# Embedding with stationary weights and a transpose back; weights rounded late; filler rows early; last scaling two images behind

### Which function is being tuned?

```python
def _L0_tok_ref(img, w, b, patch_size):          # x: 32 images, 3 x 224 x 224
    ...
    patches = patches.transpose(0, 2, 4, 1, 3, 5).reshape(B, S, C * p * p)   # 32 x 196 x 768
    out = jnp.einsum('bsk,ek->bse', patches, w) + b                          # w: 128 x 768

h = _L0_tok_ref(x, L0_tok_w, L0_tok_b, 16)
h = jnp.concatenate([h, txt], axis=1)                                        # 273 tokens per image
h = h + _L0_attn_ref(_layernorm(h, axis=-1), ...)
h = h + _L0_ffn_ref(_layernorm(h, axis=-1), ...)
# in _L0_ffn_ref:
xn = layer_norm(x, ln_g, ln_b)
top_p, top_i = jax.lax.top_k(probs, TOP_K)
h = jax.nn.gelu(jnp.einsum('bsd,edh->bseh', xn, W1) + b1)
o = jnp.einsum('bseh,ehd->bsed', h, W2) + b2
combined = jnp.einsum('bskd,bsk->bsd', sel, conf)
return layer_norm(x + combined, out_g, out_b)
```

### Which lines change?

- The embedding keeps the weights stationary and moves the 196 patches of an image (6 matmuls with 196 columns, in two parts), where the patches were stationary (12 matmuls with 128 columns, in three parts). The product lies turned, so ScalarE copies it out of PSUM and TensorE transposes it back in two pieces.
- The two halves of `W1` are scaled and split in the steps behind the last image (`first_weights` in steps 32 and 33), where they were split inside step 0. The raw `W1` lies meanwhile in the place of `W2`, so the load of `W2` (2 MB) moves from the start to behind this split.
- The filler rows of the experts' regions are written from step 32 on, from a count that lacks the last three images, with 9 blocks of 128 rows for each expert where there were 2; the scatters of the last three images wait for them.
- In the last stage scaling runs two images behind (one before), the gain three (two), output and store four (three and two); results are loaded 4 images ahead (6); the kept rows of the first four images are loaded before the wait for the last scatters.

```diff
-REGION = B * N + TT
+REGION = B * N + 2 * TT
+LEFT = 3
+TAIL = -(-(LEFT * N + TT) // 128)
...
-        stage = turned[:, half:half + NE * FH].rearrange("p (a n) -> p a n", a=2)
+        stage = w2s[:].rearrange("p (a n) -> p a n", a=2)
...
+            def fill_tails():
+                sp.wait_ge(S["tables_loaded"], 32)
+                sp.wait_ge(S["ends_ready"], 1)
+                _, ends = nc.values_load_multi_w_load_instructions(basu[0:1, :], engines=[sp.engine], min_val=0,
+                                                                   max_val=DUMMY - TAIL * 128)
+                for row, count in [*((end, TAIL) for end in ends), (DUMMY, TH)]:
+                    sp.dma_start(routed[bass.ds(row, count * 128), :].rearrange("(h p) c -> p h c", h=count),
+                                 tailt[:].unsqueeze(1).broadcast_to([128, count, ROW])).then_inc(S["tails"], 16)
             def step(i, par):
+                if last_steps(i) and i == B:
+                    fill_tails()
...
+            sp.wait_ge(S["weights_rounded"], 2)
+            sp.wait_ge(S["b1_kept"], 1)
+            sp.dma_start(w2s[:], w2).then_inc(S["w2_loaded"], 16)
...
+            for k in range(4):
+                load_kept(k, k)
...
-            slots(sp, B, [(6, load_image), (-2, store)], ring=UE)
+            slots(sp, B, [(4, load_image), (-4, store)], ring=UE)
...
+                    if isinstance(j, int) and j >= B - LEFT:
+                        pool.wait_ge(S["tails"], 16 * (NE + 1))
...
-            slots(pool, B, [(-2, gain3), (0, norm3)], ring=UE)
+            slots(pool, B, [(-3, gain3), (0, norm3)], ring=UE)
...
+            def embedded(b):
+                act.wait_ge(S["tokT_ps"], b + 1)
+                if not below(b, 1):
+                    act.wait_ge(S["tok_ps"], b)
+                nc.scalar.copy(tokT[:], PS[:, MA, 0:NPATCH]).then_inc(S["tokT_sb"], 1)
...
+                    if u == 5 and here(i + 2):
+                        embedded(i + 2)
...
-            slots(act, B, [(0, normed3), (-1, scale3)], ring=UE)
+            slots(act, B, [(0, normed3), (-2, scale3)], ring=UE)
...
+                    if u == 4 and below(i, B) and i == B - 1:
+                        dve.wait_ge(S["pos_read"], B - LEFT)
+                        v.tensor_copy(basu[:], base[0:1, :]).then_inc(S["ends_ready"], 1)
...
-                    if u in (3, 5) and below(i, 1) and i == 0:
-                        first_weights(u // 4)
+                    if u == 4 and last_steps(i) and i < B + 2:
+                        first_weights(i - B)
...
-            slots(dve, B, [(3, stats_back), (0, sum3), (-3, output), (0, stats3)], ring=UE)
+            slots(dve, B, [(3, stats_back), (0, sum3), (-4, output), (0, stats3)], ring=UE)
...
-                each = 2 * QP // 3
-                for t, q in [(n // QP, n % QP) for n in range(part * each, (part + 1) * each)]:
-                    last = mm(PS[0:R, MA, t * D:(t + 1) * D], xt[:, p, q, t * R:(t + 1) * R],
-                              wtok[:, q, :], start=(q == 0), stop=(q == QP - 1))
-                if part == 2:
-                    last.then_inc(S["tok_ps"], 1)
+                for q in range(part * QP // 2, (part + 1) * QP // 2):
+                    last = mm(PS[:, MA, 0:NPATCH], wtok[:, q, :], xt[:, p, q, :], start=(q == 0), stop=(q == QP - 1))
+                if part == 1:
+                    last.then_inc(S["tokT_ps"], 1)
+
+            def tok_rows(b):
+                pe.wait_ge(S["tokT_sb"], b + 1)
+                for t in range(2):
+                    last = tr(PS[0:R, MA, (2 + t) * D:(3 + t) * D], tokT[:, t * R:(t + 1) * R], idn[:])
+                last.then_inc(S["tok_ps"], 1)
...
-                    if u in (3, 4, 5) and here(i + 2):
+                    if u in (3, 4) and here(i + 2):
                         tok(i + 2, par, u - 3)
+                    if u == 5 and here(i + 2):
+                        tok_rows(i + 2)
```

More of the change, by code:

```diff
@@ L129, in early_fusion_kernel @@
         TA = turned[:].rearrange("p (u g b n) -> p u g b n", u=2, g=NG, b=NB)
-        stage = turned[:, half:half + NE * FH].rearrange("p (a n) -> p a n", a=2)
+        stage = w2s[:].rearrange("p (a n) -> p a n", a=2)
         arena = sb("arena", [128, HP * IMG])
         xt = arena[:, 0:2 * QP * NPATCH].rearrange("p (u q n) -> p u q n", u=2, q=QP)
+        tokT = sb("tokT", [D, NPATCH])
         H0 = sb("H0", [R, 2, NT, D])
@@ L232, in early_fusion_kernel @@
         acc = PS[:, ACC, 0:N]
-        names = """tok_weights qkv_weights small_weights w1_loaded w2_loaded b2_loaded setup_gpsimd w1_hi bv_sum bv_cols bv_ps bout_sb
+        names = """tok_weights qkv_weights small_weights w1_loaded w2_loaded tables_loaded b2_loaded setup_gpsimd w1_hi bv_sum bv_cols bv_ps bout_sb
             weights_rounded b1_ps b1_kept x0 x1 txt_loaded kept_h swap_q swap_k swap_v v_sb vp_low vp_high
-            tok_ps xnT_ps q_ps k_ps v_ps h0 bn1 bn2 bn3 stats1 stats2 stats3 rstd1 rstd1_steps xn xnT_sb hb sin_q sin_k
+            tokT_ps tokT_sb tok_ps xnT_ps q_ps k_ps v_ps h0 bn1 bn2 bn3 stats1 stats2 stats3 rstd1 rstd1_steps xn xnT_sb hb sin_q sin_k
             rope_q rope_k q_sb k_sb q_scaled scores_ps max exp recip probs probsT av_ps attn_sb proj_ps h1
@@ L328, in load @@
                 if not below(b, 2):
-                    sp.wait_ge(S["tok_ps"], b - 1)
+                    sp.wait_ge(S["tokT_ps"], b - 1)
                 sp.dma_start(xt[:, p], x[b]).then_inc(S[f"x{p}"], 16)
@@ L381, in _ @@
             sp.dma_start(b2c, b2).then_inc(S["b2_loaded"], 16)
[L383 to L389, removed]
             sp.wait_ge(S["table_ready"], 1)
-            sp.wait_ge(S["tails"], 16 * (NE + 1))
             sp.wait_ge(S["scat0"], 48 * B)
@@ L408, in _, with load_kept @@
                              ).then_inc(S["bias_row"], 16)
+            sp.wait_ge(S["kept_h"], 16 * B)
+            def load_kept(k, p):
+                sp.dma_start(H3[p], h1_dram[k].rearrange("p (t d) -> p t d", t=NT)).then_inc(S[f"in{p}"], 16)
+            for k in range(4):
+                load_kept(k, k)
             for u in range(UP):
                 sp.wait_ge(S[f"out{u}"], 16 * TH * (TILES // UP))
-            sp.wait_ge(S["kept_h"], 16 * B)
             def load_image(k, p):
@@ L419, in load_image @@
                 sp.dma_start(res[p][0:TXT, 2], rows[NPATCH:N, :]).then_inc(S[f"in{p}"], 16)
-                sp.dma_start(H3[p], h1_dram[k].rearrange("p (t d) -> p t d", t=NT)).then_inc(S[f"in{p}"], 16)
+                if not below(k, 4):
+                    load_kept(k, p)
             def store(k, p):
@@ L640, in _ @@
                 act.dma_start(stage[:, a, :], w1[:, a * 2048:(a + 1) * 2048]).then_inc(S["w1_loaded"], 16)
-            for dst, src in ((w2s, w2), (tio, tiota), (tailt, tail)):
-                act.dma_start(dst[:], src).then_inc(S["w2_loaded"], 16)
+            for dst, src in ((tio, tiota), (tailt, tail)):
+                act.dma_start(dst[:], src).then_inc(S["tables_loaded"], 16)
             def q_scale(i, g):
@@ L814, in token_stats @@
                     dve.wait_ge(S["hb"], b - 1)
-                v.tensor_tensor(H0[:, par, 0:2, :], PS[0:R, MA, 0:2 * D].rearrange("p (t d) -> p t d", t=2),
+                v.tensor_tensor(H0[:, par, 0:2, :], PS[0:R, MA, 2 * D:4 * D].rearrange("p (t d) -> p t d", t=2),
                                 btok[:].unsqueeze(1).broadcast_to([R, 2, D]), ALU.add).then_inc(S["h0"], 1)
@@ L1035, in _ @@
             dve.wait_ge(S["pos_read"], B)
-            dve.wait_ge(S["w2_loaded"], 48)
-            v.tensor_copy(basu[:], base[0:1, :]).then_inc(S["ends_ready"], 1)
+            dve.wait_ge(S["tables_loaded"], 32)
             then(v.tensor_tensor(cnt[:], base[0:1, :], region, ALU.subtract))
@@ L1314, in _ @@
             pe.wait_ge(S["attn_sb"], B)
-            pe.wait_ge(S["w2_loaded"], 48)
+            pe.wait_ge(S["w2_loaded"], 16)
             pe.wait_ge(S["weights_rounded"], 2)
```

### Where does the old version spend its time?

The page is one execution under the profiler, slowest core; times in us unless marked ns, Lnnn a source line. Parts: engine busy times, 40 slices in busy tenths (PEclk is TensorE's granted clock), DMA queues, the critical chain, the costliest instruction groups (busy, mean ns, idle before and its releaser), DMA issues.

```text
span 1214.5 us, 28860 instructions
## 1 busy us (share of the span) xinstructions
PE 1104.3 (91%) x6698; PEld 929.3 (77%) x6699; DVE 951.1 (78%) x3144; ACT 942.4 (78%) x2816; POOL 874.0 (72%) x1537
## 2 busy tenths in 40 slices
PE   5899999999999999999999999846999999996674
PEld 4688888788888888888788888626999999993221
DVE  2888999899899989989998999965666666663665
ACT  1699999999999999999999999923555555554776
POOL 2225888888888888888888888863666666664776
PEclk8899999999999999999999999977999999998998
DMA  7222333333233332333332332123222222224663
GB/s 290 55 69 69 89 88 88 87 78 88 77 89 84 84 90 74 89 81 89 82 85 74 89 70 63 45 62 99 77 81 82 82 78 77 80 56 134 188 185 98
DMA packets 122444, 110.61 MB, mean 91 GB/s; under 512 B 19396, under 2 KB 112703, under 8 KB 122002
## 3 DMA queue, kind: packets, MB, share of 16 engines
q1 hardware_dynamic: 110656, 85.90, 27.2%
q0 software_dynamic: 11008, 19.06, 5.0%
q10 hardware_dynamic: 722, 5.03, 1.1%
HBM read 51.94 MB, written 30.64 MB: 68 GB/s over the span
## 4 chain that ended last, share of the span: by engine, by line
PE 62%; DVE 17%; issue 7%; ACT 6%; POOL 4%; DMA 2%; SPq 1%; DVEq 1%; POOLq 0%; ACTq 0%
PE PS L1203 14%; PE PS L1221 13%; PE PS L1348 11%; PE PS L1155 7%; DVE turned L871 4%; PE PS L1335 3%; DVE nmax L859 3%; PE PS L1337 3%; PE PS L1336 3%; DVE bst L801 3%; ACT E L661 2%; PE PS L1173 2%; ACT w2s L774 2%; PE PS L1323 1%; PE PS L1179 1%
## 5 line engine op out<-in xcount | busy, mean ns | idle before, releaser
L1203 PE MATMUL PS<-kT,qs 128*128 128x273 f32 x1152 | 320.7, 401 | 8.3 <-ACT E L661 5.8
L1221 PE MATMUL PS<-turned,VP 128*128 128x273 f32 x1152 | 316.0, 397 | 11.7 <-ACT oT L679 9.9
L661 ACT ACTIVATE E<-PS,nmax 128x273 f32<-128x273 f32 x576 | 277.5, 494 | 55.0 <-DVE nmax L859 53.9
L670 ACT ACTIVATE E<-E,rsum 128x273 f32<-128x273 f32 x576 | 273.3, 535 | 0.1
L1221 PEld LDWEIGHTS PS<-turned,VP 128*128 128x128 f32 x1152 | 216.8, 191 | 69.1 <-issue 21.1
L859 DVE TENSOR_REDUCE nmax<-PS 128x2 f32<-128x546 f32 x288 | 205.5, 713 | 59.5 <-PE PS L1203 52.9
L569 POOL DMA_INDIRECT dram_routed<-xr,slu x192 | 193.5, 1008 | 50.0 <-issue 49.7
L1203 PEld LDWEIGHTS PS<-kT,qs 128*128 128x128 f32 x1152 | 200.1, 191 | 37.8 <-ACT E L661 7.4
L871 DVE STREAM_TRANSPOSE turned<-E 128x576 f32<-128x576 f32 x288 | 220.9, 767 | 0.0
L611 POOL DMA_INDIRECT dram_results<-arena,du x152 | 157.1, 1034 | 63.3 <-issue 62.4
L1348 PE MATMUL PS<-w2s,VP 128*128 x1216 | 148.0, 275 | 0.0
(11 more groups left out here) (167 smaller groups left out, 2000.2 us busy)
## 6 DMA issues: line engine op xcount, KB each, us to landing
arena<-in_x SPq DMA_DIRECT2D x32, 588.0 KB
spread<-vsb SPq DMA_DIRECT2D x384, 48.0 KB
arena<-dram_routed SPq DMA_DIRECT2D x76, 144.0 KB, 2.4
swapped<-rsn SPq DMA_DIRECT2D x128, 72.0 KB, 2.0
turned<-dram_results SPq DMA_DIRECT2D x32, 196.0 KB
dram_h<-H SPq DMA_DIRECT2D x32, 147.0 KB
w1hl<-dram_h SPq DMA_DIRECT2D x32, 147.0 KB
out<-VP SPq DMA_DIRECT2D x32, 98.0 KB
```

Of the source, the lines that this page charges most:

```text
L661: nc.scalar.activation(E[:, (par * NU + u) % EB, t, 0:N], PS[:, 2 * ((par + u) % 2) + t, 0:N], ACT.Exp, bias=nmax[:, u, t:t + 1], accum_ou ...
L670: last = nc.scalar.activation(rows, rows, ACT.Copy, scale=rsum[:, u, t:t + 1])
L1203: last = mm(PS[:, 2 * ((par + u) % 2) + t, 0:N], qs[:, g, block].rearrange("p a n -> p (a n)"), kT[:, par, 0:N], start=True, stop=True)
L1221: last = mm(PS[:, ACC, 0:N], VP[:, par, m // NB, m % NB, :], TA[:, par, m // NB, m % NB, 0:N], start=(m == 0), stop=(m == 2 * NB - 1))
```

### How long did it take before?

| | before |
|---|---|
| median of three runs | 1215.42 us (1213.96 to 1222.51) |
| profiled execution, its own time | 1216.41 us |
| its span | 1214.5 us |
| TensorE matmul busy | 1104.3 us (91%) |
| VectorE busy | 951.1 us (78%) |
| ScalarE busy | 942.4 us (78%) |
| GpSimd busy | 874.0 us (72%) |
| DMA, mean | 91 GB/s |
| attention stage | from the start to about 800 us |
| tiles of the experts | about 829 to 1100 us |
| last stage | about 1107 us to the end |

### What was predicted before the run?

It took TensorE to make up most of the attention chain, VectorE pacing two fifths of each step, and GpSimd or ScalarE to set the last stage. Sum: 1215 - 8 - 6 + 2 - 13 - 1 = 1189 us, range 1180 to 1202.

### What happened to the run time?

Run time went down by 0.73%.

The kernel after takes 1211.9 us (median of 20 runs, 1206.5 to 1215.4) against 1216.6 us for the kernel before (20 runs beside it, 1213.5 to 1228.3, in two groups: 11 up to 1217.0 us and 9 from 1221.0 us). The ratio is 0.9927, with a 95% interval from 0.9903 to 0.9951: 0.5 to 1.0% faster, where 1189 us was forecast.

The account below looks back on a forecast made before the run.

Parts of the forecast that it names:

- the start: Up to the third image's embedding: VectorE's split of W1 no longer holds back the maxima, TensorE idle stretches go; 6 us saved.
- the drain: Behind the last maximum: filler issues behind the routing go, but 5.3 MB of new fillers make scatters wait; net cost 2 us.
- the steady steps: Attention stage: new embedding saves TensorE 0.43 us per image, 13 us if it always set the pace; 8 us counted.
- the last stage: Final stage: an image falls from 3.1 us to about 2.65 us, saving 13 us over some 29 images.
- early kept rows: Last stage: loading kept rows early gives 1 us more.
- a ring that carries three images in place of two: Last stage: the loop through all engines carries three images, so GpSimd or ScalarE with gaps set about 2.65 us per image.
- It ends near 800 us: Drain: new fillers, 5.3 MB at 290 GB/s, take 18 us from about 780 us; with other traffic they end near 800 us.
- TensorE's idle stretch before 52.65 us goes: Start: this 3.81 us idle stretch vanishes, and smaller ones with it, 6 us in all.
- TensorE's instructions make up most of the chain: Attention stage: the ground for pricing the embedding by TensorE's saving, 0.43 us per image, counted as 8 us.
- The rival named in the prediction: Every image: TensorE waits about 1 us for ScalarE's copy; with late drain fillers, near 1222 us; slower by over 1%: 0.03.

### Why was the prediction wrong?

The prediction had the direction right and the size wrong: 26 us forecast; measured are 4.7 us between the medians, 6.4 us between the profiled executions, and 9 us by the ratio of 0.9927. Three steps failed in the direction of the loss: the start (11.7 us worse than forecast), the drain (10.4 us worse) and the steady steps (6.0 us worse); the last stage was 10 us better than forecast, which hid part of it. Stretch by stretch:

**The main cause of the measured outcome: the last stage gave 24.0 us (forecast 13 and 1 for early kept rows), and the rest of the change gave back 17.6 us.** With the change of the last stage alone the kernel takes 1190.8 us (ratio 0.9741), with all four parts 1211.9 us; between the medians the rest costs 21.1 us. The mechanism was right, a ring that carries three images in place of two; its size was off. I had added about 0.4 us of hand-overs to an average load of 2.3 us on GpSimd and came to 2.65 us per image; measured are 2.33 us, because GpSimd's own operations (0.86 for the power, 0.82 for the gain, 0.51 for three small ones) follow one another with two gaps of 0.07 us once nothing outside holds them. That GpSimd or ScalarE would be the bound was right for both: ScalarE's work takes 2.31 us per image and fills its time. The forecast's 0.4 us of gaps is the term that was mis-sized; the measured gaps add to about 0.1 us.

**The drain, from the last maximum of scores to the first tile load: forecast +2 us, measured +12.4 us. This was the largest loss.** Without the early fillers and the late weights it took 39.4 us, with the weights late 44.3 us, with the fillers early 46.0 us, with both 52.4 us. Three causes lie in this, the first and the last shown by a run of their own, the second by a run and its timeline:

- The fillers. "It ends near 800 us" failed: they began at 787 us and not at 780, and 8 times 648 KB and 144 KB took 22.2 us, some 246 GB/s and not 290; other transfers had the rest of the 270 GB/s of that stretch. More important, I priced the waiting scatters as a small delay, although GpSimd runs in order and the norm of the last image stands behind the held scatters. With the fillers put back behind the last count the drain shortens by 8.1 us; with the weights early, the early fillers alone cost 6.0 us against the kernel before.
- The late split of W1. I gave it no term in the drain, since VectorE is idle there. But it stops GpSimd: operations of 0.2 us took 1.2 and 2.3 us beside it, and with the fillers put back the drain is still 4.3 us longer than before. The trace of the kernel before had it already, in the first image, in the timeline (start, length, engine, line, operation): an operation of GpSimd (`kT`) ran 2.36 us beside the same split, and 0.79 us elsewhere.

```profile
40.28 2.76 DVE L978 SCALAR_TENSOR_TENSOR w1hl<-turned,small,w1hl 128x2048 fp32r<-128x2048 f32 x1
41.33 2.36 POOL L482 TENSOR_TENSOR kT<-rc,swapped 128x288 f32<-128x288 f32 x1 [0.43 <-DMA swapped<-rsn]
```

- The late load of W2, 2 MB in the middle of the last scatters. I had no term for it. The last scatter of image 29 took 7.12 us to land, and the rows of the last image wait for it; with the load moved behind the last normalization the drain took 48.7 us, 3.7 us less (one profiled execution each).

**The start, up to the embedding of the third image: forecast -6 us, measured +5.7 us.** "TensorE's idle stretch before 52.65 us goes" was true, and it brought nothing, because TensorE ran the first image at half its clock instead. The stretch windows of the kernel before, from 26 us (busy us of TensorE, granted clock, DMA share, GB/s):

```profile
26.00:28.00 2.00, 0.58 (x3) 1.00 0.66 268
28.00:30.00 2.00, 1.68 (x10) 1.00 0.24 47
30.00:32.00 2.00, 2.00 (x19) 1.00 0.31 59
```

and of the kernel after:

```profile
26.00:28.00 2.00, 1.16 (x4) 1.00 0.57 220
28.00:30.00 2.00, 0.86 (x5) 0.87 0.29 74
30.00:32.00 2.00, 2.00 (x9) 0.50 0.28 74
...
48.00:50.00 2.00, 2.00 (x7) 0.51 0.00 1
50.00:52.00 2.00, 2.00 (x18) 1.00 0.00 0
```

From 30 to 50 us the granted clock is 1.00 (2.4 GHz) before and 0.50 (1.2 GHz) after: 19 records in two us against 9. The kernel before pays a shorter stretch of 0.50 later, from 54 to 60 us. Neither part of the change is the only cause. With the embedding alone put back the clock was at 0.50 from 30 to 44 us, and the third image's embedding came at 54.5 us; with the weights and fillers put back it was at 0.50 from 30 to 50 us and the embedding came at 61.9 us; with the weights alone put back it was at 0.50 only from about 29 to 32 us, and the embedding came at 53.8 us. The last two kernels are the same program up to the last image, so these 8 us are a difference between runs. Three kernels that begin with the program of the kernel after had 58.0, 60.8 and 61.1 us. How much of the 5.7 us belongs to the change is therefore open, and so is the part of the embedding and of the weights in it.

How the runs of a kernel lie can be seen from their mean granted clock. Counting runs with 0.969 or more: 6 of the 20 runs of the kernel before whose clocks are known, 4 of 4 with the last stage alone, 5 of 10 with the weights put back, 0 of 20 for the kernel after, and 0 of 4 for each of the four other experiments. With `W1` split in the first image that makes 15 of 38 runs (10 of 24 with the old embedding, 5 of 14 with the new one), and with the late split 0 of 32, whatever the embedding. That points to the late weights and not to the embedding, but it does not prove it, since the mean also counts the drain, where TensorE stood at 0.50 from 820 to 845 us in the kernel after and at 0.70 on average in the kernel before, in which the tiles had begun by then. For the same reason equal means are not equal starts, and what the change would be worth at an equal start is not shown. The Trainium skill, TensorE: Matmul & The Clock Gate, section "What's actually happening", states that the same kernel can begin with a different number of slow matmuls from run to run; the two starts of one program above, at 0.50 for 20 us and for some 3 us, agree.

**The steady steps, from the embedding of the third image to that of the last: forecast -8 us, measured -2.0 us, and even that is not the embedding's.** The sum of TensorE's work was nearly right (0.99 us per part against 0.98 forecast; 7.8 us less busy in 500 us, 0.37 us per image against 0.43). The step that failed is "TensorE's instructions make up most of the chain", taken for a price: ScalarE was busy 94% of the time there and got the copy of 0.33 us per image (95%), and the chain moved to it; TensorE idled 8.0 us more for ScalarE's copies in those 500 us. From the third image to the last, the kernel after and the same kernel with the old embedding take 684.8 and 684.9 us. The 2.0 us against the kernel before are in the main its stretch at half clock from 54 to 60 us, which lies behind the third image's embedding: the four profiled executions with such a stretch there took 686.1 to 688.0 us, the four without 684.8 to 685.6 us. That ScalarE's copy in particular holds the step is read from the chain and not isolated by a run. In the last two images, where I had no term, all kernels with the new embedding took 48.9 to 49.8 us and those with the old one 47.5 to 47.9 us; why was not followed.

**The rival named in the prediction** did not come: TensorE's transposes do not wait about 1 us in every image for the copy; in the trace after they sat idle for it four times in 32 images, 2.5 us in all. By the steady steps the copy took back what TensorE saved, as work on a full engine.

What stays open: what exactly lets the clock fall near 29 us, and how much of the start's loss the change causes. The kernel before idled 2.38 us in one piece before 27.42 us and kept the clock; the kernel after idled 0.72 and 1.96 us and lost it; the kernel with the embedding and the last stage alone idled 2.00 and 0.68 us and lost it too. The idle times alone do not order these cases.

### What carries over to other kernels?

When two or three engines are over 90% busy, work that is taken from one and given in part to another can bring nothing, as here; ask which engine is next, and price the step by it. In a drain, where a single chain sets the end, moving "idle time" work in must be checked for three things at once: who waits behind it in order, which transfers it meets, and whether a large VectorE operation lands on small GpSimd operations that are on the chain. Before a loss at the start is put down to a change, two programs with the same start should be compared: here they differed by 8 us. A ring between engines was cheap to deepen here, and the result is found from the engine with the longest own sequence, gap by gap, rather than from average loads.

### What was not expected of the hardware?

- Beside VectorE's split of W1 (1.28 us with one large input, 2.35 us with two) GpSimd's operations on 6 elements ended when VectorE's did: 1.19 and 2.31 us for 0.21 and 0.20. GpSimd's issue of indirect DMAs stretched from 0.96 to 1.79 and 2.79 us beside the second part of the split (814.34 to 818.00 us), and not with the split early.
- The same program differed by 15 us from run to run (1199.9 to 1215.4 us), and the time went with the mean granted clock (0.973 to 0.958). In the kernel after, which lacks the idle stretch near 50 us, the clock was not higher: its fall came earlier, at 30 us in place of 54.
- 5.46 MB of fillers, in rows of 576 bytes, took 22.2 us, about 246 GB/s, with all traffic at 270 GB/s and a DMA share of 0.97; the last stage moved up to 249 GB/s at a share of 0.82, that is some 300 GB/s of a full share (an estimate from these two numbers).
- GpSimd's power on 98 x 3 elements takes 0.86 us, where its other operations of that size take 0.15 to 0.20 us; it is as long as the multiplication by the gain on 98 x 384 elements (0.82 us), and the two make up most of the last stage's 2.33 us per image.
